# Self attention in four quarters, per-head exponentials in one unit of the 16-head attention, and the constant adds on GpSimd, in an eight-stage transformer kernel

## The edit

Self attention: four quarters of four heads, one bank each, with a maximum, exponentials, transposes and a copy of their own; VectorE copies two of the quarters and ScalarE two (TURNED). The scale of the scores is put in the head mask, and for HeadsL1 in the query weights, so the small multiplication after the maximum goes. The first unit of HeadsL1 in both sequences (DIRECT) takes the exponentials per head from PSUM on ScalarE, with the sum. Adds of constants (f1_lnb, f2_b2, s_bo, and xl into x_res) go from VectorE to GpSimd. The low-rank stage computes x U1 and then V1 on it, where the kernel before multiplied by a product U1 V1 prepared ahead. ORDER is another one, and FILLS has 84 matmuls for 65 (WARM stays at 6).

```diff
+DIRECT = ((0, 0), (1, 0))
+TURNED = "DDAA"
...
-                act.wait_ge(lr_h_psum[s.t], 1)
+                elif i == 3:
+                    act.wait_ge(lr_h_psum[s.t], 1)
+                    act.copy(lrp[s.t], s.low).then_inc(lr_h_ready[s.t], 1)
...
-                if A is LS:
-                    ch.link(dve.tensor_reduce(top, sc, AX.X, ALU.max, negate=True))
-                    ch.after()
-                    dve.tensor_scalar(s.mx[:, u * 8:u * 8 + A.jh], s.mx[:, u * 8:u * 8 + A.jh], A.d ** -0.5, None,
-                                      ALU.mult).then_inc(LS.shift_ready[s.t], 1)
...
-            on = {"pe": (0, 1, 2, 4, 5, 7, 6, 9), "act": (0, 1, 10, 2, 3, 4, 5), "dve": (0, 1, 10, 2, 3, 5, 6, 7, 9), "pool": (9,)}
+            on = {"pe": (0, 1, 2, 4, 5, 14, 15, 7, 6, 16, 9),
+                  "act": (0, 1, 10, 2, 3, 12, 13) + tuple(i for i, e in zip((4, 5, 14, 15), TURNED) if e == "A"),
+                  "dve": (0, 1, 2, 3, 12, 13) + tuple(i for i, e in zip((4, 5, 14, 15), TURNED) if e == "D") + (17, 6, 7, 9),
+                  "pool": (10, 9)}
...
+            def top_dve(s, dve, ch, j):
+                dve.wait_ge(LS.s_psum[s.t], LS.u0 + j // 2 + 1)
+                dve.tensor_reduce(s.mx[:, j * QS:(j + 1) * QS], bank[s.side.b[j]].rearrange("p (i k) -> p i k", i=QS),
+                                  AX.X, ALU.max, negate=True).then_inc(LS.shift_ready[s.t], 1)
+
+            def exps_act(s, act, j):
+                act.wait_ge(LS.shift_ready[s.t], LS.u0 + j + 1)
+                for i in range(QS):
+                    h = j * QS + i
+                    ins = act.activation(s.ebuf[:, h * P:(h + 1) * P], bank[s.side.b[j]][:, i * P:(i + 1) * P],
+                                         ACT.Exp, bias=s.mx[:, h:h + 1], accum_out=s.rs[:, h:h + 1])
+                ins.then_inc(LS.exp_ready[s.t], 1)
+
+            def turn_pe(s, pe, j):
+                pe.wait_ge(LS.exp_ready[s.t], LS.u0 + j + 1)
+                for i in range(QS):
+                    h = j * QS + i
+                    ins = pe.transpose(bank[s.side.b[j]][:, i * P:(i + 1) * P], s.ebuf[:, h * P:(h + 1) * P], ident)
+                ins.then_inc(LS.pt_psum[s.t], 1)
...
             def pool(s, pool, order, i):
+                if i == 10:
+                    pool.wait_ge(xl_ready[s.t], 1)
+                    pool.wait_ge(bo_ready, 1)
+                    pool.tensor_tensor(tok(xl, s.t), tok(xl, s.t), W("s_bo"), ALU.add).then_inc(added[s.t], 1)
+                    return
```

More of the change, by code:

```diff
@@ L165, in build @@
         hT = ebuf
-        lrh = pT
+        lrh, lrp = pT, [b[:, 1024:1024 + P] for b in pT]
         cw, cwT = each("cw", [P, P]), each("cwT", [P, P])
@@ L218, in build @@
                                                                 ("var_ready", "rstd_ready", "xn_ready", "xnT_psum", "xnT_ready")]
+        added, xl_ready = [[sem(f"{n}{t}") for t in range(T)] for n in ("added", "xl_ready")]
         post_var, post_rstd = [[sem(f"{n}{t}") for t in range(T)] for n in ("post_var", "post_rstd")]
@@ L302, in fill_pe @@
                     keep_busy(pe, b[3], times)
-                elif isinstance(s, (OneHead, LowRank)):
+                elif isinstance(s, OneHead):
                     keep_busy(pe, b[3], times)
+                elif isinstance(s, LowRank):
+                    assert i != 2
+                    keep_busy(pe, b[2], times)
                 elif isinstance(s, Experts):
@@ L308, in fill_pe @@
                 elif i in (4, 5):
-                    read = s.A.shift_ready if s.A is L1 else s.A.exp_ready
-                    pe.wait_ge(read[s.t], s.A.u0 + i - 3)
-                    keep_busy(pe, b[0 if i == 4 else 2], times)
+                    pe.wait_ge(s.A.exp_ready[s.t], s.A.u0 + i - 3)
+                    keep_busy(pe, b[i - 4 if s.A is LS else 0 if i == 4 else 2], times)
                 elif i in (8, 9):
@@ L676, in add_dve @@
                     dve.wait_ge(cw_ready[t], s.M.k + 1)
+                    if s.M is M3:
+                        dve.wait_ge(added[t], 4)
                 if e:
@@ L787, in pool @@
                 M, t = s.M, s.t
+                if i == 0:
+                    pool.wait_ge(xn_ready[t], M.n + 1)
+                    if M is M1:
+                        pool.wait_ge(in_third, 16)
+                    pool.tensor_tensor(tok(x_res, t), tok(x_res, t), W("f1_lnb") if M is M1 else tok(xl, t),
+                                       ALU.add).then_inc(added[t], 1)
+                    return
                 if i == 1 and M is M1:
@@ L819, in build @@
         LS = HeadsKind(2, 7, HS, DS, P)
+        recip_ready = [sem(f"recip_ready{t}") for t in range(T)]
         k1_psum, k1d_ready, k1a_ready, v1_psum, v1_ready, a1_psum, a1d_ready, a1a_ready = [sem(n) for n in (
@@ L836, in __init__ @@
                 s.oT, s.mx, s.rs = oT[t], mx[t], rs[t]
+                s.on = dict(s.on, pool=tuple(4 + u for u in range(2) if (A.k, t, u) in EVEN_POOL) + s.on["pool"])
             def e_unit(s, u):
@@ L930, in exps_act @@
                 act.wait_ge(A.shift_ready[s.t], A.u0 + u + 1)
-                if A is not L1:
+                if A is L3 or (s.t, u) in DIRECT:
                     for p in range(A.jh):
@@ L967, in dve @@
                     into = tok(xl if A is LS else x_res, t)
+                    if A is LS:
+                        dve.wait_ge(added[t], 3)
                     ch.after()
@@ L1007, in even_dve @@
                 dve.wait_ge(A.exp_ready[s.t], A.u0 + u + 1)
-                if A is L1:
+                if A is L1 and (s.t, u) not in DIRECT:
                     ch.link(dve.tensor_reduce(r, e, AX.X, ALU.add))
                     ch.after()
+                if (A.k, s.t, u) in EVEN_POOL:
+                    dve.reciprocal(s.rs[:, 16 + u * 8:16 + u * 8 + A.jh], r).then_inc(recip_ready[s.t], 1)
+                    return
                 ch.link(dve.reciprocal(s.rs[:, 16 + u * 8:16 + u * 8 + A.jh], r))
@@ L1016, in pool @@
             def pool(s, pool, order, i):
+                if i in (4, 5):
+                    u, A = i - 4, s.A
+                    if (A.k, s.t, u) in EVEN_POOL:
+                        e = s.e_unit(u).rearrange("p (h k) -> p h k", h=A.jh)
+                        pool.wait_ge(recip_ready[s.t], sum((k, s.t, v) in EVEN_POOL for k, v in ((0, 0), (0, 1), (1, 0), (1, 1))
+                                                           if (k, v) <= (A.k, u)))
+                        pool.tensor_tensor(e, e, s.rs[:, 16 + u * 8:16 + u * 8 + A.jh, None].to_broadcast((P, A.jh, A.nk)),
+                                           ALU.mult).then_inc(A.even_ready[s.t], 1)
+                    return
+                if i == 10:
+                    pool.wait_ge(xl_ready[s.t], 1)
+                    pool.wait_ge(bo_ready, 1)
+                    pool.tensor_tensor(tok(xl, s.t), tok(xl, s.t), W("s_bo"), ALU.add).then_inc(added[s.t], 1)
+                    return
                 norm_pool(pool, order, s.A.n + 1, s.t)
@@ L1129, in dve @@
                     wq = l1_w[:, 0:C1 * P].rearrange("p (c d) -> p c d", c=C1)[:, :, 0:P - 1]
-                    dve.tensor_tensor(wq, wq, W("l1_last")[:, :, None].to_broadcast((P, C1, P - 1)),
-                                      ALU.subtract).then_inc(w1_ready, 1)
+                    wb = l1_w[:, 0:C1 * P].rearrange("p (c d) -> p c d", c=C1)[:, :, P - 1]
+                    ch.link(dve.tensor_scalar(W("l1_last"), W("l1_last"), float(D1) ** -0.5, None, ALU.mult))
+                    ch.link(dve.tensor_scalar(wb, wb, float(D1) ** -0.5, None, ALU.mult))
+                    ch.after()
+                    dve.scalar_tensor_tensor(out=wq, in0=wq, scalar=float(D1) ** -0.5,
+                                             in1=W("l1_last")[:, :, None].to_broadcast((P, C1, P - 1)),
+                                             op0=ALU.mult, op1=ALU.subtract).then_inc(centred, 1)
                 elif i in (0, 1):
@@ new lines, in pe, with act @@
+            def pe(s, pe, i):
+                if i in (4, 5, 14, 15):
+                    s.turn_pe(pe, i % 10 - 4 + i // 10 * 2)
+                elif i in (6, 16):
+                    s.weigh_pe(pe, i // 10)
+                elif i == 7:
+                    s.sums_pe(pe)
+                else:
+                    Heads.pe(s, pe, i)
+            def act(s, act, i):
+                if i in (2, 3, 12, 13):
+                    s.exps_act(act, i % 10 - 2 + i // 10 * 2)
+                elif i in (4, 5, 14, 15):
+                    j = i % 10 - 4 + i // 10 * 2
+                    act.wait_ge(LS.pt_psum[s.t], LS.u0 + j + 1)
+                    act.copy(s.pT[:, j * 512:(j + 1) * 512], bank[s.side.b[j]][:, :]).then_inc(s.turned_ready(j), 1)
+                else:
+                    Heads.act(s, act, i)
@@ new lines, in dve @@
+            def dve(s, dve, ch, i):
+                if i in (2, 3, 12, 13):
+                    s.top_dve(dve, ch, i % 10 - 2 + i // 10 * 2)
```

(56 more changed lines are left out.)

74 lines of the change are left out of this document (34 added, 40 removed), and 11 rows, old and new, of the table FILLS.

## What the kernel has to compute

```python
x = x + L0_xattn(_layernorm(x), ctx, mask)        # one head
x = x + L0_ffn(_layernorm(x))                     # 8 experts of 128, top 1, gelu
x = x + L1_xattn(_layernorm(x), ctx, ctx)         # 16 heads of 64: softmax(Q K / sqrt(64)) V
x = x + L1_ffn(_layernorm(x))                     # 8 experts of 512, top 2, layernorm with ln_w, ln_b
x = x + L2_xattn(_layernorm(x), ctx, ctx)         # one head
x = x + L2_ffn(_layernorm(x))                     # gelu(x U1 V1 + b1) U2 V2 + b2, rank 32, 512 wide
x = x + L3_xattn(ctx, _layernorm(x), mask)        # 8 heads of 64, keys: context and tokens
x = x + L3_ffn(_layernorm(x))
# L3_ffn: x = x + o @ wo + bo (self attention, 16 heads of 8, 128 x 128 scores per head),
#         then 8 experts of 512, top 1, relu
```

## Baseline

| what | value |
|---|---|
| median of 3 runs | 189.64 us (187.31 to 196.76) |
| the profiled execution | 188.37 us, span 186.6 us |
| cores, span | 181.9 to 186.6 us |
| TensorE busy | 165.5 us (89%) |
| VectorE, ScalarE busy | 102.7 us (55%), 107.7 us (58%) |
| GpSimd busy | 17.0 us (9%) |
| matmuls on the zero tile | 71, which the trace shows as 142 records, 24.2 us |

### Profiler output for the unedited kernel

The page is one execution under the profiler, slowest core; times in us unless marked ns, Lnnn a source line. Parts: engine busy times, 40 slices in busy tenths (PEclk is TensorE's granted clock), DMA queues, the critical chain, the costliest instruction groups (busy, mean ns, idle before and its releaser), DMA issues.

```text
span 186.6 us, 3722 instructions; the slowest of 8 cores (181.9 to 186.6 us)
## 1 busy us (share of the span) xinstructions
PE 165.5 (89%) x1364; PEld 146.4 (78%) x1364; DVE 102.7 (55%) x315; ACT 107.7 (58%) x349; POOL 17.0 (9%) x36
## 2 busy tenths in 40 slices
PE   7866999789799999999988997998679689999993
PEld 7856768567689899999856776696466589999992
DVE  4457446899965637225465547996823725410222
ACT  2112474443767548456738499754593895595650
POOL 1325000110010101002022100011020100100000
PEclk9998899999999999999999999999966999999999
DMA  4899999999400000000000000000000000000000
GB/s 129 233 259 342 352 335 322 345 346 351 190 0 4 0 4 2 0 0 4 0 0 4 0 2 0 4 2 0 4 0 0 0 5 0 0 4 0 4 0 28
DMA packets 2985, 15.26 MB, mean 82 GB/s; under 512 B 459, under 2 KB 1560, under 8 KB 2072
## 3 DMA queue, kind: packets, MB, share of 16 engines
q1 hardware_dynamic: 2392, 14.63, 24.0%
q10 hardware_dynamic: 576, 0.40, 0.8%
HBM read 14.89 MB, written 0.13 MB: 81 GB/s over the span
## 4 chain that ended last, share of the span: by engine, by line
PE 57%; ACT 15%; DVE 14%; DMA 6%; issue 3%; POOL 2%; ACTq 1%; DVEq 0%
PE psum L595 16%; PE psum L600 15%; ACT ebuf L935 7%; DMA mask_i<-in_mask 6%; PE psum L873 3%; DVE x_res L681 3%; PE psum L1204 2%; PE psum L891 2%; PE psum L908 2%; ACT ebuf L666 2%; PE psum L1086 2%; PE psum L1068 2%; PE psum L1286 1%; DVE mx L991 1%; DVE ebuf L999 1%
## 5 line engine op out<-in xcount | busy, mean ns | idle before, releaser
L666 ACT ACTIVATE ebuf<-psum,small 128x128 f32<-128x128 f32 x144 | 40.0, 379 | 19.4 <-PE psum L595 19.4
L600 PE MATMUL psum<-f_w,ebuf 128*128 128x128 f32 x288 | 37.5, 277 | 0.1
L595 PE MATMUL psum<-xnT,f_w 128*128 128x128 f32 x288 | 37.1, 277 | 0.0
L600 PEld LDWEIGHTS psum<-f_w,ebuf 128*128 128x128 f32 x288 | 34.7, 192 | 1.2 <-ACT ebuf L666 0.8
L595 PEld LDWEIGHTS psum<-xnT,f_w 128*128 128x128 f32 x288 | 34.4, 192 | 0.0
L288 PE MATMUL psum<-warm 128*128 128x128 f32 x142 | 24.2, 311 | 1.5 <-DVE warm L1475 1.2
L288 PEld LDWEIGHTS psum<-warm 128*128 128x128 f32 x142 | 21.4, 221 | 3.6 <-issue 1.3
L681 DVE SCALAR_TENSOR_TENSOR x_res<-psum,cw,x_res 128x128 f32<-128x128 f32 x32 | 10.9, 349 | 18.3 <-PE psum L600 17.9
L935 ACT ACTIVATE ebuf<-psum,mx 128x128 f32<-128x128 f32 (+1 forms) x48 | 17.9, 412 | 4.4 <-DVE mx L993 4.2
L263 POOL TENSOR_TENSOR rstd<-ve,mhalf 128x1 f32<-128x1 f32 x18 | 11.1, 617 | 85.2 <-DVE ve L247 75.6
L873 PE MATMUL psum<-small,ebuf 128*77 128x128 f32 (+1 forms) x64 | 9.6, 297 | 4.3 <-ACT ebuf L935 4.0
(11 more groups left out here) (200 smaller groups left out, 257.5 us busy)
## 6 DMA issues: line engine op xcount, KB each, us to landing
f_w<-in_f SPq DMA_DIRECT2D x4, 2048.0 KB, 30.4
l_w<-in_l SPq DMA_DIRECT2D x4, 512.0 KB, 13.7
small<-in_small SPq DMA_DIRECT2D x1, 1437.5 KB, 28.8
f_w<-in_f SPq DMA_DIRECT2D x1, 1024.0 KB, 9.1
l_w<-in_l SPq DMA_DIRECT2D x1, 1024.0 KB, 30.0
small<-in_third SPq DMA_DIRECT2D x1, 212.0 KB, 14.9
small<-in_first ACTq DMA_DIRECT2D x1, 205.5 KB, 3.4
out_x<-x_res SPq DMA_DIRECT2D x2, 64.0 KB, 1.6
```

Source lines behind the costliest of these rows:

```text
L595: ins = pe.matmul(s.hidden(k), s.w1(k // M.fc, k % M.fc), tok(xnT, s.t), start=True, stop=True)
L600: ins = pe.matmul(s.y_at(e), s.h_at(e, c), s.w2(e, c), start=(c == 0), stop=(c == s.M.fc - 1))
L666: act.activation(s.h_at(k // M.fc, k % M.fc), s.hidden(k), M.func, bias=W(M.b1)[:, k:k + 1]).then_inc(hT_ready[t], 1)
```

## Forecast, written ahead of the run

Expert matmuls on TensorE were taken to bound 58-91 us and 155 us to the end, softmax chains the rest; 2.5 + 1 + 1 = 4.5 us off 189.6 gives 185.1, taken as 184.5 us, range 180.5 to 188.5.

## On the chip

Faster: a run takes 5.4% less time than it did.

The changed kernel takes 177.42 us (median of 4 runs, lowest 177.26) against 188.73 us for the kernel before (median of 4). The ratio is 0.9456, 95% interval 0.9433 to 0.948, so it is 5.4% faster. It is taken over the undisturbed executions alone: one of the kernel before (196.76 us) and one of the changed kernel (190.11 us, the four cores of one die at a mean clock of 0.854 to 0.856) were much longer, so it is closer to 1 than the quotient of the medians. The predicted 184.5 us had the direction right and was 7.1 us too high, outside its range.

A forecast was written before the change was run, and what follows sets the result against it.

The forecast's parts named there:

- the clock: TensorE's clock at 0.73 from 140 to 146 us costs up to 1.6 us; shorter waits and more zero-tile matmuls may return 1 us.
- the order and the placement of the zero-tile matmuls: Whole kernel: no gain was assigned to the new step order or to where the zero-tile matmuls stand.
- a possible delay: Opposite case: 19 further zero-tile matmuls delay needed ones, exponentials and low-rank trip lengthen the chain; 191 us; over 2% slower 0.06.
- Self attention in quarters: Self attention: about 0.8 us less per sequence, 1 us for the pair from overlap and moved copies; together 2.5 us.
- the wait for maxima: Self attention: 1.24 us wait per sequence for eight heads' maximum; with quarters the first maximum should take half.
- Moving two copies from ScalarE to VectorE: Self attention: relieves ScalarE, the engine in the chain; shares 1 us for the pair with transposes and copies under exponentials.
- The 16-head attention: Per-head exponentials take 3.2 us off VectorE but add short ones on ScalarE; much only shifts the wait, 1 us gained.
- The last stretch fixed: From 155 us to the end, expert matmuls on TensorE set the time: 32 us whatever happens before.
- The adds on GpSimd: Adds moved to GpSimd spare about 0.5 us of the chain.
- the low-rank factors: Low-rank stage: a copy and a matmul more, one after the other, cost about the 0.5 us that the adds spare.

## Looking back

### Why the prediction was wrong

- **The main cause of the gain is that operations, step order and idle matmuls were changed together, and only together keep TensorE both fed and at its full clock.** The changed kernel takes 177.4 us. With the old list of zero-tile matmuls alone put back it takes 189.8 us; with the old step order alone put back 202.2 us, measured on a chip where the changed kernel with two copies moved to ScalarE takes 178.0 us. The new operations in the old order with the old zero-tile matmuls take 195.6 us against 187.4 us for the kernel before, a loss. The old operations with the new order and zero-tile matmuls take 190.2 us (ratio 1.000 to 1.022), no gain. In the changed kernel sequence A enters the 16-head attention 15.8 us ahead of B, where it had 4.4 us. That this lead is how the order works is argued from the traces and not shown: with the old operations the same early start of A brought nothing.
- **How the 11.2 us of the slowest span divide.** The slowest core went from 186.6 to 175.4 us. At the full clock one core went from 181.9 to 174.7 us, 7.2 us; the other 4.0 us are clock, as the slowest core was 4.7 us above that core before and is 0.7 us above it now. Of the 7.2 us, some 3 us are the quarters of the self attention and some 1.6 us the per-head exponentials, by the runs without them on cores at the full clock. This leaves an estimated 2.6 us for order, placement of the zero-tile matmuls, adds and low-rank stage together.
- **The steps that failed are the clock, priced at 1 us, and the order and the placement of the zero-tile matmuls, priced at nothing.** The prediction added 2.5 us for the self attention, 1 us for the 16-head attention and 1 us for the clock, from durations in the old timeline. It gave no reason for leaving out the new order, although the strings of steps decide which wait is filled with what, and it counted the zero-tile matmuls only as a possible delay. These two steps make most of what it missed: 4.0 us where it had 1 us, and about 2.6 us where it had nothing.
- **The clock: right mechanism, term too small.** The prediction read up to 1.6 us off the window from 140 to 146 us (mean clock 0.73) and hoped for 1 us of it. That window holds only the second half of a stretch of 6.8 us at 1.2 GHz from 136.5 us, and another of 3.4 us stood at 17.0 us; windows over all of it give at most 5.2 us. With 14 more zero-tile matmuls the kernel before gained 1.8 us (185.5 us, ratio 0.990, 0.986 to 0.995). The Trainium skill, in "TensorE: Matmul & The Clock Gate", Part 1, says that the slow state is the default and that activity releases it; the traces here agree, as in the profiled execution these 14 idle matmuls removed every stretch at 1.2 GHz from inside the kernel.
- **The placement of the zero-tile matmuls is more than clock.** With the old list in the changed kernel the eight mean clocks are 0.949 to 0.981 instead of 0.994 to 1.000, and the kernel takes 12.4 us more. On the slowest core the clock explains at most 9.6 of the 12.9 us by which it is behind the same core of the changed kernel. Needed work also starts later: the last product of A's first attention by 1.6 us at the full clock, behind 19 idle matmuls in that attention instead of 10.
- **Self attention in quarters: nearly right at the full clock.** The prediction had 2.5 us for the pair of sequences; with self attention back in units of eight heads the kernel took 183.4 us, 6.0 us more, of which about 3 us at the full clock. The half maxima take 0.68 us against 1.22 us, and the wait for maxima changed by 1.6 us as priced. In the quarters A's experts start 2.0 us and B's 3.8 us earlier; transposes and weighing (the product with the values) of early quarters no longer wait for all eight heads, and TensorE is busy from 140 to 150 us, where with units of eight heads three of the eight cores have a stretch at half the clock. Moving two copies from ScalarE to VectorE, thought part of it, brought about 0.5 us.
- **The 16-head attention: right direction, somewhat small.** The prediction had 1 us; with the per-head exponentials off in both sequences the kernel took 179.7 us, 2.3 us more, of which about 1.6 us at the full clock.
- **The last stretch fixed, whatever happens before it, as expert matmuls set its time: nearly right.** From A's first expert of the last stage to the end, core 3 took 37.8 us before and 36.6 us after. What moved is its start, by 6.0 us at an equal clock.
- **The adds on GpSimd (0.5 us gained) and the low-rank factors (as much lost) were not run alone.** The trace shows A's low-rank stage longer (5.9 to 7.9 us) and B's hardly (6.6 to 7.0 us), and 1.2 us of TensorE work for the prepared product gone; the net effect stays open.

### What to carry to other kernels

Where two independent sequences share the engines, price the interleaving along with the instructions: see which stage of one lies under the waits of the other. Measure a stretch of low clock from its start to its end and on every core, as one window over a part of it hides the rest. Idle matmuls that hold TensorE's clock belong to one order of steps: after any change of order read the granted clock by stage on every core and place them anew, and look also at the needed work behind them. A change that is made of parts is tested by taking each part out of the finished kernel, not only by adding it to the old one; here the new operations alone were a loss, and order and idle matmuls alone no gain. Then read what a part is worth on cores at an equal clock, as otherwise each part that was taken out is charged for the clock as well.

### What the hardware showed that was not expected

- The same program on the same chip has cores with and without stretches at 1.2 GHz: before, core 3 and 7 had none and span 181.9 and 182.0 us, core 0 had one of 3.4 us at 17.0 us and one of 6.8 us at 136.5 us and spans 186.6 us.
- A low mean clock came in pairs of cores (0 and 1, 2 and 3, 4 and 5, 6 and 7). On the second chip each of seven executions of the kernel before had one to three such pairs at 0.84 to 0.85, spanning 198.7 to 200.1 us, and its time of 201.0 us is theirs; all other cores there span 181.6 to 186.3 us. What brings it on isn't shown.
- A third value, 0.81, appears between the two levels: in the changed kernel on cores 4 to 7, for 5.3 to 5.7 us from about 20.6 us; in the kernel before with 14 more idle matmuls, on cores 0 to 3 for 7.5 to 7.7 us from about 24 us and on cores 4 to 7 for 15.2 us from about 26 us. The Trainium skill names it in "TensorE: Matmul & The Clock Gate", Part 1, as a limit of 13/16 of the clock for a whole die when three of its cores run dense matmuls. 13/16 is 0.81, and in these two kernels all four cores of the die have it. With self attention in units of eight heads, though, cores 4 and 5 had it for 15.2 us and cores 6 and 7 not at all, so here it also came for a pair. In the kernel before with 14 more idle matmuls it costs at most 1.4 to 2.9 us a core (7.5 to 15.2 us at a shortfall of 0.19), which takes back a part of what the full clock saves.
